# Graph attention in fp32 on one core: scores issued ahead of the value products, and the fourth graph's output and layer norm moved

### Which function is being tuned?

```python
def ref(x, encoding_bias, Wq, Wk, Wv, bv, Wo, bo):
    q = (x @ Wq.T).reshape(B, N, NUM_HEADS, HEAD)
    k = (x @ Wk.T).reshape(B, N, NUM_HEADS, HEAD)
    v = (x @ Wv.T + bv).reshape(B, N, NUM_HEADS, HEAD)
    a = jnp.einsum('bnhd,bmhd->bhnm', q, k) * SCALE + encoding_bias[:, None, :, :]
    pad_mask = jnp.all(a == 0, axis=-1)
    a = jnp.where(pad_mask[..., None], -jnp.inf, a)
    a = jnp.nan_to_num(jax.nn.softmax(a, axis=-1))
    o = jnp.einsum('bhnm,bmhd->bnhd', a, v).reshape(B, N, HIDDEN)
    return o @ Wo.T + bo
x = _layernorm(x + ref(x, adj, ...), axis=-1)
```

### Which lines change?

On TensorE, each step issues its scores first and the value products behind them; the scores take over the wait for the copies of the last transposes. In the third step, the output projection of graph 3 goes from the first half to the end of the second half, behind the next group's first two query and key projections. On VectorE the logits come ahead of the low part of the attended values, the last unit's row scale comes behind the wait for the next step's scores, and the fourth residual, its statistics and the layer norm's mean and variance go to the first step of the next turn. On ScalarE the first unit's exponential comes ahead of the rounding of the attended values. On GpSimd the bias additions go from the first to the second step, and the power for the layer norm to the first step of the next turn.

```diff
 # GpSimd
-                    if prev and s == 0:
+                    if prev and s == (1 if cur else 0):
                         for b in range(GB):
                             add_bo(g - 1, b)
...
+                        if prev2 and cur and s == 0 and j == 1:
+                            pool.wait_ge(var_eps_done, at(g - 2, 1, 0))
+                            nc.gpsimd.tensor_tensor(inv_std[:], var_eps[:], neg_half[:], ALU.pow).then_inc(inv_std_done, 1)
...
-                        if prev and cur and s == 2 and j == 3:
+                        if prev and cur and not nxt and s == 2 and j == 3:
 # ScalarE
+                    if cur:
+                        exp_unit(g, GB * s, prev)
                     if w and s < 2:
                         round_oT(*w, first=False)
                     if cur:
-                        exp_unit(g, GB * s, prev)
 # VectorE
                     if cur:
                         logits_waits(g, s)
+                        if s:
+                            scale_of_rows(g, GB * s - 1)
+                        elif prev:
+                            scale_of_rows(g - 1, UNITS - 1)
+                        for j in range(GB):
+                            minus_logits(g, GB * s + j)
                     w = chunk_of(g, s - 2, prev, cur)
+                    if prev2 and cur and s == 0:
+
+                        residual(g - 2, 3, ps_proj[OUT_BANK[3]])
+                        statistics(g - 2, 3)
+
+                        dve.wait_ge(stats_done, at(g - 2, GB, GB - 1))
                     if w and s < 2:
                         low_oT(*w)
-                    if prev and cur and s == 2:
-                        residual(g - 1, 0, ps_proj[OUT_BANK[0]])
-                    if cur:
-                        for j in range(GB):
-                            minus_logits(g, GB * s + j)
+                    if prev2 and cur and s == 0:
+                        for b in range(GB):
+                            nc.vector.bn_aggr(mean_var[:, b], stats[:, b]).then_inc(mean_done, 1)
+                        var_plus_eps(g - 2, 0, GB, var_eps_done)
...
                     if prev and cur and s == 2:
+                        residual(g - 1, 0, ps_proj[OUT_BANK[0]])
                         residual(g - 1, 1, ps_proj[OUT_BANK[1]])
-                        residual(g - 1, 2, ps_proj[OUT_BANK[2]])
...
                     if prev and cur and s == 2:
-                        residual(g - 1, 3, ps_proj[OUT_BANK[3]])
+                        residual(g - 1, 2, ps_proj[OUT_BANK[2]])
...
-                    if prev and cur and s == 2:
-                        for b in range(GB):
-                            mean_and_variance(g - 1, b)
-                        var_plus_eps(g - 1, 0, GB, var_eps_done)
...
-                    if cur:
-                        scale_of_rows(g, GB * s + 3)
+                    if cur and not nxt and s == 2:
+                        scale_of_rows(g, UNITS - 1)
+                        residual(g - 1, 3, ps_proj[OUT_BANK[3]])
+                        statistics(g - 1, 3)
+                        for b in range(GB):
+                            mean_and_variance(g - 1, b)
+                        var_plus_eps(g - 1, 0, GB, var_eps_done)
 # TensorE
             def scores(g, c, prev):
                 pe.wait_ge(qk_copied, at(g, 2 * NC, 2 * c + 1))
+                if c == STEPS - 1:
+                    pe.wait_ge(probs_T_done, at(g, UNITS, GB - 1))
+                elif prev:
+                    pe.wait_ge(probs_T_done, at(g - 1, UNITS, GB * (c + 2) - 1))
...
                 if s == 2 and prev:
-                    for b in (1, 2, 3):
-                        pe.wait_ge(*((v_done, at(g, GB, b + 1)) if b < 3 else (y_done, at(g - 1, GB, 0))))
+                    for b in (1, 2):
+                        pe.wait_ge(v_done, at(g, GB, b + 1))
                         project_out(g - 1, b, ps_proj[OUT_BANK[b]])
...
                 if s == 0:
                     pe.wait_ge(qk_copied, at(g, 2 * NC, 2))
+                    if prev2:
+                        pe.wait_ge(y_done, at(g - 2, GB, GB - 1))
                     project_qk(g, 4)
...
+                if s == 2 and prev:
+                    pe.wait_ge(y_done, at(g - 1, GB, 0))
+                    project_out(g - 1, 3, ps_proj[OUT_BANK[3]])
...
                 for s in range(STEPS):
+                    if cur:
+                        scores(g, s, prev)
                     if w := chunk_of(g, s - 2, prev, cur):
                         values(*w, very_first=w[0] is g and not prev and w[1] == 0)
                     if cur:
-                        scores(g, s, prev)
                         first_half(g, s, prev2, prev)
```

More of the change, by code:

```diff
@@ L486, in body @@
                     if prev and cur and s == 2:
-                        for b in range(GB):
+                        for b in range(3):
                             statistics(g - 1, b)
```

### What did one profiled run look like?

How to read it: one execution, slowest core, us unless ns; L and a number is a source line. 1 busy time by engine, 2 the same in 40 slices (tenths; PEclk the granted TensorE clock), 3 DMA queues, 4 the chain that set the end, 5 groups by cost and what they waited for, 6 DMA issues and landing times.

```text
span 637.0 us, 19007 instructions
## 1 busy us (share of the span) xinstructions
PE 608.9 (96%) x5856; PEld 531.1 (83%) x5856; DVE 567.0 (89%) x2555; ACT 471.5 (74%) x1874; POOL 369.7 (58%) x390
## 2 busy tenths in 40 slices
PE   5979999999999999999999999999999999999982
PEld 3867989889798888988889798988979898898971
DVE  5885898989989898998999999899998989899786
ACT  2777688777877887788687868877786887778770
POOL 2275474665737477573756757376574746758342
PEclk9979999999999999999999999999999999999998
DMA  7210031210313112031310303131031312201112
GB/s 260 96 50 18 3 116 52 98 68 0 115 49 115 49 56 109 0 115 49 115 49 14 138 12 115 49 115 50 0 116 49 115 49 88 77 0 51 50 51 99
DMA packets 29862, 44.97 MB, mean 71 GB/s; under 512 B 1168, under 2 KB 27536, under 8 KB 29840
## 3 DMA queue, kind: packets, MB, share of 16 engines
q1 hardware_dynamic: 29840, 44.70, 20.3%
HBM read 32.11 MB, written 12.58 MB: 70 GB/s over the span
## 4 chain that ended last, share of the span: by engine, by line
PE 90%; DVE 5%; DMA 2%; issue 1%; ACT 1%; POOL 0%; POOLq 0%; DVEq 0%
PE ps_proj L532 31%; PE ps_proj L541 16%; PE ps_proj L551 15%; PE ps_scores L573 13%; PE ps_scores L564 8%; PE ps_oT L585 7%; DVE neg_logits L373 1%; DMA w_raw<-in_wvT 1%; DVE y L435 1%; DMA w_raw<-in_wkT 1%; DMA out<-y 1%; DVE y L419 0%; ACT probs_T L293 0%; DVE abs_max L381 0%; DVE xT_hi L412 0%
## 5 line engine op out<-in xcount | busy, mean ns | idle before, releaser
L277 ACT ACTIVATE probs<-neg_logits,neg_max 128x128 f32<-128x128 f32 x768 | 299.9, 403 | 117.1 <-DVE neg_max L373 117.1
L233 POOL TENSOR_TENSOR probs<-probs,row_scale 128x512 f32<-128x512 f32 x192 | 205.4, 1070 | 246.1 <-DVE row_scale L391 240.5
L373 DVE CUSTOM_DVE_ANT_0 neg_logits<-ps_scores,neg_adj 128x128 f32<-128x128 f32 x768 | 165.5, 286 | 0.1
L277 ACT ACTIVATION_READ_ACCUMULATOR probs<-neg_logits,neg_max 128x1 f32 x768 | 153.1, 199 | 0.0
L381 DVE TENSOR_REDUCE abs_max<-neg_logits 128x4 f32<-128x512 f32 x192 | 125.9, 676 | 0.0
L293 ACT COPY probs_T<-ps_scores 128x512 f32<-128x512 f32 x192 | 98.8, 599 | 11.2 <-PE ps_scores L573 11.2
L573 PE MATMUL ps_scores<-ident,probs 128*128 128x128 f32 x768 | 94.5, 277 | 6.2 <-DVE neg_max L373 3.8
L573 PEld LDWEIGHTS ps_scores<-ident,probs 128*128 128x128 f32 x768 | 86.9, 143 | 14.3 <-issue 6.8
L551 PE MATMUL ps_proj<-wo_hi,oT_hi 128*128 128x384 f32 x189 | 65.9, 349 | 2.9 <-DVE oT_lo L396 2.9
L391 DVE SCALAR_TENSOR_TENSOR row_scale<-abs_max,inv_sum 128x4 f32<-128x4 f32 x192 | 61.3, 319 | 6.6
L551 PE MATMUL ps_proj<-wo_hi,oT_lo 128*128 128x384 f32 x189 | 64.0, 338 | 0.0
(11 more groups left out here) (59 smaller groups left out, 1038.3 us busy)
## 6 DMA issues: line engine op xcount, KB each, us to landing
x_rows<-in_x SPq DMA_DIRECT2D x16, 768.0 KB, 4.5
xT_raw<-in_xT SPq DMA_DIRECT2D x15, 768.0 KB, 5.5
out<-y SPq DMA_DIRECT2D x15, 768.0 KB, 3.6
adj_raw<-in_adj SPq DMA_DIRECT2D x16, 256.0 KB, 3.6
xT_raw<-in_xT SPq DMA_DIRECT2D x3, 256.0 KB, 4.8
out<-y SPq DMA_DIRECT2D x2, 384.0 KB, 2.5
w_raw<-in_wkT SPq DMA_DIRECT2D x1, 576.0 KB, 3.9
w_raw<-in_wqT SPq DMA_DIRECT2D x1, 576.0 KB, 6.6
```

Of the source, the lines that this page charges most:

```text
L233: nc.gpsimd.tensor_tensor(e, e, row_scale[:, u % E_RING].unsqueeze(2).to_broadcast([P, HC, N]), ALU.mult).then_inc(probs_scaled, 1)
L277: last = nc.scalar.activation(probs[:, r, h], neg_logits[:, u % A_RING, h], ACT.Exp, scale=-1.0, bias=neg_max[:, r, h:h + 1], accum_out=ex ...
L373: last = nc.vector.tensor_tensor_reduce(out=neg_logits[:, u % A_RING, h], in0=ps_scores[h][:, b * N:(b + 1) * N], in1=neg_adj[:, b], scale ...
```

### How fast was the old version?

| | |
|---|---|
| time, median of 3 | 638.74 us |
| the profiled execution | 639.0 us, span 637.0 us |
| TensorE busy | 608.9 us (96%) |
| VectorE busy | 567.0 us (89%) |
| ScalarE busy | 471.5 us (74%) |
| GpSimd busy | 369.7 us (58%) |
| mean granted TensorE clock | 0.99 |
| chain that ended last | TensorE 90%, VectorE 5%, DMA 2% |

### Faster or slower?

The kernel now needs 20.2% more time.

The changed kernel takes 767.19 us (median, 765.97 to 767.98) against 638.51 us; the ratio is 1.2019, with a 95% interval of 1.2007 to 1.2032. The time is 128.7 us longer, where 636.4 us was forecast.

What follows compares the result with a forecast made beforehand. TensorE was taken to bound the loop. From 638.7 us, 3.4 us came off for the first-step stall, 1.5 us was added for the third step and 0.4 us came off for start and end: 636.4 us, range 633.8 to 640.2.

Steps and rivals of the forecast that it cites:

- What the projection's move costs: Third step: without the output projection between scores and transposes, VectorE's logits end slightly late, 0.1 us a turn, 1.5 us in all.
- The way to slower that was named: Third step: row scale ahead of logits takes 1.0 us, TensorE stands 0.8 us more a turn, 642 to 648 us; slower 0.15.
- The stall of 0.23 us in the first step: First step: TensorE's transposes wait for the last logits; removing this over some 15 turns saves 3.4 us.
- The layer norm's parts fit into VectorE's idle 2.7 us: VectorE, each turn: the moved layer norm work fits into 2.7 us of idle time; no cost was added.
- the scores may stand first at no price: TensorE, each step: scores issued about 1.0 us earlier; no cost was counted for this order.
- The start and the end of the program: Outside the loop's turns: start and end taken as 0.4 us better together.

### Why was the prediction wrong?

The main cause, outright: the change puts the output projection of graph 3 last in the third step on TensorE, but left a wait for that very projection in the middle of ScalarE's third step. ScalarE there rounds new attended values into the buffer that the projection still reads, so the rounding waits for it. ScalarE takes its instructions in order (it started nothing else in the 7.22 us of this wait), so the four transposed copies, two exponential units and the key and query copies of the next turn stood behind the wait, and TensorE could not begin the next turn's scores without them. TensorE stood 6.89 us in each of 14 turns and then lost 2.2 us more on average, as its next work ran at half clock at first: with 0.23 us gained, about 8.9 us a turn, where the turns were measured to be 8.95 us longer. That is 125 of 128.7 us. With the attended values in two buffers, which removes that wait and reorders nothing, the time fell from 767.2 to 644.8 us; with the wait kept, but the rounding placed behind the query copy, to 646.8 us.

Point by point:

- What the projection's move costs was taken as a tighter third step alone, 0.1 us a turn, 1.5 us in all. This is the step that failed. The prediction followed the move on TensorE and in the time of VectorE's logits, and put at nothing, without a reason, what it does to ScalarE, which waits for that projection too. ScalarE's rounding has that wait in the source, and in the kernel before it cost 0.6 us in all, because the projection ended at 308.41 us and ScalarE came to the rounding at 308.44 us. There was next to no room: the move put the projection's end 7.2 us behind the point at which ScalarE gets there. In the changed kernel the wait is 104.1 us.
- The way to slower that was named (a row scale of 1.0 us ahead of the third step's logits, 642 to 648 us) was another mechanism and a small one. TensorE's gap came from ScalarE and not from VectorE.
- The stall of 0.23 us in the first step was read rightly, and it went: the transposes start 0.70 us behind the last projection group in place of 0.93 us. The kernel before has it in 13 turns, where 15 were counted. With both new waits out of the way (two buffers, and the normalising placed later) a turn takes 37.50 us against 37.68 us, and the kernel 636.6 us against 638.2 us beside it.
- The third step was forecast to lose 0.1 us a turn. In the changed kernel it loses 0.04 us; that the big gap gives VectorE time to catch up is likely, but was not tested by itself. With the gap gone (two buffers) a turn is 0.59 us longer than before though it gains 0.23 us in its first step, so the loss is 0.82 us a turn, most of it ahead of the third step's transposes.
- "The layer norm's parts fit into VectorE's idle 2.7 us" counted work and left out a wait. The mean and variance are now made in the same step as the normalising, with GpSimd's power between them, and in the kernel with two buffers VectorE waits 13.0 us in 14 turns for it. It was late from there to the third step's logits. With two absolute maxima taken ahead of that wait, the time fell from 644.8 to 636.6 us. The wait costs TensorE time only together with the moved projection: with the projection put back alone VectorE waits 13.9 us for the power, and the third step's transposes come without delay.
- That the scores may stand first at no price was true only beside the projection's move: with the projection put back alone, the scores wait 0.90 us a turn for the query copy, which the value products had covered, and the kernel takes 649.5 us.
- The start and the end of the program were taken as 0.4 us better together, with no row behind it. The changed kernel has a new wait of 3.8 us near its end, in which TensorE stands once for a residual.

The Trainium skill says the same of ScalarE's order ("TensorE: Matmul & The Clock Gate", in the section "Architectural detail: the array is 16× 32×32, not 1× 128×128"): "ACT/DVE are strict FIFO". The trace agrees: ScalarE started nothing between the end of its exponential unit at 454.38 us and the rounding at 461.59 us, though the transposes whose copies come next had begun at 453.81 us and TensorE had gone on to the projections behind them at 455.52 us.

What stays open is small: of the 3.4 us outside the 14 turns' share the new wait of 3.8 us near the end is the one large piece, and the small differences of the first and last turns beside it were not taken apart. Why the slow work behind the gap costs 1.4 us in one turn and 2.9 us in another was not tested.

### What carries over to other kernels?

Before moving an instruction, list every wait on the semaphore that it raises, on all engines, those that now cost nothing above all, and ask how much room each has, where in its queue it stands and what stands behind it. Here the free wait had next to no room. Moving a producer to the end of a step while a consumer of its event stays in the middle turns a free wait into a serial chain through an in-order engine; give the buffer a second copy, or move the waiting instruction behind what the next step needs. And where two stages of a chain through another engine move into one step, put independent work between them.

### What did the runs show of the hardware that was not expected?

The long gap on TensorE cost more than its length. After 6.89 us without matmuls the granted clock was 0.50 (1.2 GHz of 2.4) for the following 5.3 us in the turn shown, then 1.00 again, and work of 2.92 us took 5.31 us. Over the 14 turns the work behind the gap took between 1.4 and 2.9 us more than in the kernel before, 31 us in all, a quarter of the loss; TensorE's busy time grew by 30.5 us. Two shorter gaps close together did it too: with the value products first again on TensorE, gaps of 2.8 and 2.9 us with 1.1 us of value products between them were followed by a granted clock of 0.50 (95.0 to 100.0 us of that trace). With graph 3's projection put back, the gap of 0.90 us in each turn left the granted clock at 1.00 in all the stretches of the loop, so it cost its length only. The two levels are those of the Trainium skill ("TensorE: Matmul & The Clock Gate", the section "What's actually happening"), 1.2 GHz and 2.4 GHz; the trace's 0.50 and 1.00 agree.
